# Two 3x3 convolutions as 64x64 TensorE tiles, with high and low input parts in their own tensors and the deviation taken on ScalarE

## The chip, the cores and the metric

One core of a Trainium2 chip. The metric is the device time of one launch in microseconds; the kernel before takes 73.79 us (median of two runs, 73.78 and 73.80). Lower is better.

## The reference, cut to what matters

The input is 8 images of 64 channels of 16x16 (N = 256 positions). Two attention layers come first and are not touched. Behind them:

```
# third stage: batch norm, relu, 3x3 conv, twice
xhat = (x - mean) * rsqrt(var + EPS);  out = relu(xhat * gamma0 + beta0)
out = conv3x3(out, E0 * sign(w0))          # padding 1, E0 = mean |w0|
out = relu(batch_norm(out, gamma1, beta1))
out = conv3x3(out, E1 * sign(w1)) + x
# fourth stage: quaternion whitening
cov of 4 groups of 16 channels over all positions, Cholesky, triangular solve,
a 4x4 weight per channel, bias
```

## The kernel before, in words

A tile has 128 partitions: 64 channels of image group g = 0 in partitions 0 to 63, of g = 1 in 64 to 127 (`lanes(g)`). Each group has four images, called quarters q = 0 to 3, side by side in the free dimension, 256 columns each. All engines have their own instruction list, in the order of the text, tied by semaphores; nothing is reordered by a planner.

Stage three for n = 0, 1. A small matmul (`combine`, L742) brings the `bn_stats` of both groups together in two goes, three quarters and then the last; VectorE (DVE) makes mean and variance of it (`mv`, L1038), GpSimd (POOL) raises the variance to -0.5 (`rstd`, L407). Each input value is then split into a high fp16 part and a low fp16 part (value minus high part), since the weights, +-1 times a power of two in bf16 (`taps`), are exact. `conv_in[n][g]` is a tensor for one group with 128 partitions: the high part in the group's own 64 (`lanes(g)`), the low part in the other 64, and a border of zeros around each image (18x18), set by four POOL memsets (L344, L387). So a convolution is, for each quarter and each of 9 taps, one matmul for each group with 128 rows, 64 weight columns and 256 moving columns, read through the padded window (L753): 72 matmuls a convolution, the two groups side by side in the column halves of the array. `conv(n, q)` waits for both parts of the quarter and goes through the quarters one after another.

How the parts come about: for q = 0, DVE makes `z0 = (x - mean) * gamma'` (L1042) without waiting for `rstd`; behind `rstd`, ScalarE (ACT) makes the high part of group 0 (L521, 64 partitions), DVE the line `act32` (L999), the high part of group 1 (L1001) and both low parts (L1005 twice). For q = 1 to 3, POOL first makes the scale and shift (`bn_s`, `bn_b`, L410 to L414), ACT the activation `act32` (L534, or L531) and one high part of 64 partitions (L538), DVE the other high part (L1014, L1017) and one low part (L1023), POOL the other low part (L423).

DVE takes `bn_stats` of each finished quarter of the first convolution (L1029). In the second one, PE puts a small matmul (`pb_pivot`, L826) behind the first quarter, from which ACT makes `npre` (L543) and four `xc` (L547); DVE adds result and shortcut to `yc` (L1077); PE transposes `yc` (L778, two PSUM banks in turn, `transposed(0)` and `(1)` between taps 5 and 6 of the last quarter), ACT copies the transposes (`yt`, L552), and `gram` (L786) multiplies them. A chain of small steps on DVE, POOL and ACT, with matmuls on a constant (`keep_warm`, L597, counts in `WARM`) beside it, ends in the last matmuls (L861) and the two stores.

ACT loads one table set at its start (L443) and uses Exp, Ln, Sign, Relu and Identity of it.

Of the kernel before, what the change touches and what calls it, by code (L numbers as in the profile page):

```python
# [15 lines left out]
F16 = mybir.dt.float16  # L16
BF16 = mybir.dt.bfloat16
U32 = mybir.dt.uint32
# [4 lines left out]
P = 128  # L23
B, C, H, W = 8, 64, 16, 16
G = 2
# [16 lines left out]
WP = W + 2  # L42
# [7 lines left out]
WARM = (4, 13, 2, 9, 3, 15)  # L50
# [68 lines left out]
def build(nc, x, attn_w, params, consts, select, conv_w, out):  # L119
    with ExitStack() as ctx:  # L120
# [32 lines left out]
        tap_all = sb("tap_all", [P, G, C])  # L153
# [12 lines left out]
        z0 = [sb(f"z0{n}", [P, N]) for n in range(2)]  # L166
# [4 lines left out]
        conv_in = [[sb(f"conv_in{n}{g}", [P, PAIRS, H + 2, WP], F16) for g in range(G)] for n in range(2)]  # L171
# [33 lines left out]
        pb_yt = banks[4:6]  # L205
# [15 lines left out]
        pads_set = sem("pads_set")  # L221
# [25 lines left out]
        act_out, hi0_out, hi1_out = sem("act_out"), sem("hi0_out"), sem("hi1_out")  # L247
        hi1_dve, hi1_first = sem("hi1_dve"), sem("hi1_first")
        lo0_out, lo1_out, lo1_first = sem("lo0_out"), sem("lo1_out"), sem("lo1_first")
        conv_mm, stats_out, z0_out = sem("conv_mm"), sem("stats_out"), sem("z0_out")  # L250
        base_out, last_stats, x_last = sem("base_out"), sem("last_stats"), sem("x_last")
        yc_out, pre_out, xc_out = sem("yc_out"), sem("pre_out"), sem("xc_out")
        yt_mm, yt_out = sem("yt_mm"), sem("yt_out")
# [56 lines left out]
        def padded(t, rows, q):  # L310

            return t[rows, q, 1:H + 1, 1:W + 1]
# [26 lines left out]
        def _(pool):  # L339

            zeroed = [t[:].rearrange("p b r w -> p (b r w)").bitcast(U32) for t in conv_in[0] + conv_in[1]]
# [32 lines left out]
            pool.wait_ge(pads_set, 1)  # L374
# [5 lines left out]
            for i in range(ITERS - 1):  # L380
                shifts(i + 1)
                pool.wait_ge(shift_out, i + 2)
                if PAIRS <= i + 3 < ITERS:
                    later_parts(i + 3)
                if 1 <= i < len(zeroed):
                    pool.wait_ge(part2_out, min(max(i + 4, PAIRS), ITERS))
                    nc.gpsimd.memset(zeroed[i], 0).then_inc(pads_set, 1)  # L387
                    pool.wait_ge(pads_set, i + 1)
# [6 lines left out]
            mh = kst[:, K_MH:K_MH + 1]  # L395
# [6 lines left out]
            for n in range(2):  # L402

                pool.wait_ge(var_out, n + 1)
                if n == 1:
                    pool.wait_ge(lo1_out, PAIRS - 1)
                nc.gpsimd.tensor_tensor(rstd[n][:], mv[n][:, 1:2], mh, ALU.pow).then_inc(rstd_out, 1)  # L407
                pool.wait_ge(rstd_out, n + 1)
                pool.wait_ge(z0_out, n + 1)
# [6 lines left out]
                for q in range(1, PAIRS):  # L416

                    pool.wait_ge(act_out, n * (PAIRS - 1) + q)
                    if q == 1:
                        pool.wait_ge(hi1_dve, n + 1)  # L420
                    else:
                        pool.wait_ge(hi1_out, n * (PAIRS - 2) + q - 1)
                    nc.gpsimd.tensor_tensor(padded(conv_in[n][1], lanes(0), q), img(act32[lanes(1), quarter(q)]),  # L423
                                            padded(conv_in[n][1], lanes(1), q), ALU.subtract).then_inc(lo1_out, 1)
            pool.wait_ge(lo1_out, 2 * (PAIRS - 1))
# [13 lines left out]
        def _(act):  # L439
# [71 lines left out]
            for n in range(2):  # L511
                if n == 1:
                    act.wait_ge(tap_mm, 1)
                    nc.scalar.activation(tap_all[:], pb_taps.unsqueeze(1).to_broadcast([P, G, C]),
                                         ACT.Identity).then_inc(tap_sum_out, 1)
                act.wait_ge(rstd_out, n + 1)
                act.wait_ge(z0_out, n + 1)
                act.wait_ge(pads_set, 4)
                beta = bn_t[n][:, 5:6]
                rows = lanes(0)  # L520
                nc.scalar.activation(padded(conv_in[n][0], rows, 0), img(z0[n][rows]), ACT.Relu,  # L521
                                     scale=rstd[n][rows], bias=beta[rows]).then_inc(hi0_out, 1)
                act.wait_ge(shift0_set, n + 1)
                for q in range(1, PAIRS):
                    src = xs[LAYERS][:, quarter(q)] if n == 0 else pb_conv[0][q][:, 0:N]
                    if n == 1:

                        act.wait_ge(lo0_out, q + 1)
                        act.wait_ge(lo1_out, q)
                    if n == 1 and q == 1:  # L530
                        nc.scalar.activation(act32[:, quarter(q)], src, ACT.Relu, scale=bn_s[n][:],  # L531
                                             bias=bn_b[n][:], accum_out=act_sum[:]).then_inc(act_out, 1)
                    else:
                        nc.scalar.activation(act32[:, quarter(q)], src, ACT.Relu, scale=bn_s[n][:],  # L534
                                             bias=bn_b[n][:]).then_inc(act_out, 1)
                    g, hi_out = (0, hi0_out) if q == 1 else (1, hi1_out)
                    rows = lanes(g)
                    nc.scalar.activation(padded(conv_in[n][g], rows, q), img(src[rows]), ACT.Relu,  # L538
                                         scale=bn_s[n][rows], bias=bn_b[n][rows]).then_inc(hi_out, 1)
# [6 lines left out]
            for q in range(PAIRS):  # L546
                nc.scalar.activation(xc[:, quarter(q)], xs[LAYERS][:, quarter(q)], ACT.Identity,  # L547
                                     bias=npre[:]).then_inc(xc_out, 1)

            for q in range(PAIRS):  # L550
                act.wait_ge(yt_mm, q + 1)
                nc.scalar.activation(yt[:, 2 * q:2 * q + 2],  # L552
                                     pb_yt[q % 2][:, 0:2 * P].rearrange("p (k g c) -> p k g c", k=2, g=G),
# [25 lines left out]
        def _(pe):  # L579
# [168 lines left out]
            def conv_taps(n, q, some):  # L748
                for k in some:
                    dy, dx = divmod(k, 3)  # L750
                    for g in range(G):

                        last = mm(img(pb_conv[n][q][lanes(g), 0:N]), taps[n][:, k, :],  # L753
                                  conv_in[n][g][:, q, dy:dy + H, dx:dx + W],
                                  start=(k == 0), stop=(k == TAPS - 1))
                if k == TAPS - 1:
                    last.then_inc(conv_mm, 1)

            def inputs_ready(n, q):

                pe.wait_ge(lo0_out, n * PAIRS + q + 1)
                if q == 0:
                    pe.wait_ge(lo1_first, n + 1)
                else:
                    pe.wait_ge(lo1_out, n * (PAIRS - 1) + q)

            def conv(n, q):
                inputs_ready(n, q)
                conv_taps(n, q, range(TAPS))

            def transposed(q):

                pe.wait_ge(yc_out, q + 1)
                if q >= 2:
                    pe.wait_ge(yt_out, q - 1)
                for k in range(2):
                    col = (2 * q + k) * P
                    last = nc.tensor.transpose(pb_yt[q % 2][:, k * P:(k + 1) * P], yc[:, col:col + P], ident)  # L778
# [27 lines left out]
            for q in range(PAIRS):  # L806
                conv(0, q)
# [6 lines left out]
            for k in range(TAPS):  # L814
# [3 lines left out]
            pe.wait_ge(z0_out, 2)  # L818
            mm(pb_small[:, R_COL:R_COL + Q * Q], kst[:, K_REP:K_REP + P], kst[:, K_EPSN:K_EPSN + Q * Q],
               start=True, stop=False, skip_group_check=True)  # L820
            conv(1, 0)

            pe.wait_ge(tap_sum_out, 1)
            pe.wait_ge(act_out, PAIRS)
            pe.wait_ge(hi0_out, PAIRS + 2)
            mm(pb_pivot, tap_all[:].rearrange("p g c -> p (g c)"), act_sum[:],  # L826
               start=True, stop=True).then_inc(pivot_mm, 1)
            conv(1, 1)
            conv(1, 2)

            inputs_ready(1, PAIRS - 1)
            conv_taps(1, PAIRS - 1, range(0, 5))
            transposed(0)
            transposed(1)
            conv_taps(1, PAIRS - 1, range(5, TAPS))
            gram(0)
            transposed(2)
            gram(1)
            transposed(3)
            gram(2)  # L840
            gram(3)
# [24 lines left out]
        def _(dve):  # L866
# [128 lines left out]
            def first_inputs(n):  # L995

                if n == 1:
                    dve.wait_ge(lo1_first, 1)
                step(ve.tensor_scalar(act32[:, quarter(0)], z0[n][:], rstd[n][:], bn_t[n][:, 5:6],  # L999
                                      ALU.mult, ALU.add))  # L1000
                ve.tensor_scalar(padded(conv_in[n][1], lanes(1), 0), img(act32[lanes(1), quarter(0)]), 0.0, None,  # L1001
                                 ALU.max).then_inc(hi1_first, 1)
                for g, done, lo_out in ((1, (hi1_first, n + 1), lo1_first), (0, (hi0_out, n * PAIRS + 1), lo0_out)):
                    dve.wait_ge(*done)
                    ve.scalar_tensor_tensor(padded(conv_in[n][g], lanes(1 - g), 0),  # L1005
                                            img(act32[lanes(g), quarter(0)]), 0.0,
                                            padded(conv_in[n][g], lanes(g), 0),
# [193 lines left out]
```

## Time and profile before

| | us |
|---|---|
| median of two runs | 73.79 |
| profiled execution, own time | 74.02 |
| span of its profile | 72.2 |
| PE / DVE / ACT / POOL busy | 61.4 / 50.4 / 46.8 / 27.3 |
| first convolution, first matmul | 46.73 |
| second convolution, first matmul | 55.38 |
| end of the last `gram` | 63.17 |

The profile's times run from the start of the span; 1.8 us of the execution lie around it. A matmul's record is about 0.27 us long for 256 columns in bf16, while its followers start beside it, so a row that puts many matmuls together tells the rate and not the single duration. The fp32 matmuls have two records each.

### The profile page before, as it was taken

To read this page: it belongs to the slowest core of one execution; us is meant where nothing else is said; L and a number is where in the kernel's file an instruction comes from. 1 tells how busy PE (TensorE), PEld (TensorE's weight loads), DVE (VectorE), ACT (ScalarE), POOL (GpSimd) and SP (SyncE) were. 2 spreads that over 40 slices of the span, in tenths; PEclk is the share of its full clock that TensorE was granted. 3 is DMA by queue.
4 is the path that set the end of the run, shared out by engine and by line. 5 is a ranking of instruction groups with operands and counts; after the bars stand their busy time and mean duration, and the time that the engine had idled before them with its cause. 6 is when DMAs were issued, how large, how long until landed. Compare 5 with 4: busy or idle time off the path is not lost.

```text
span 72.2 us, 1594 instructions
## 1 busy us (share of the span) xinstructions
PE 61.4 (85%) x520; PEld 35.2 (49%) x520; DVE 50.4 (70%) x132; ACT 46.8 (65%) x137; POOL 27.3 (38%) x68
## 2 busy tenths in 40 slices
PE   5987865669998999997867999899997999999910
PEld 2243631334553536352523575387855887664400
DVE  0029799587787778786997546999679996277440
ACT  0610598939898998989995931991048995435440
POOL 7001507830574839472023074284052730006200
PEclk9999999999999999999999999999999999999999
DMA  0989920000000000000000000000000000000025
GB/s 2 219 256 213 347 104 0 0 0 0 0 0 0 14 0 0 0 5 5 0 0 0 9 0 0 0 0 0 9 0 0 0 0 0 9 0 0 0 93 197
DMA packets 2167, 2.67 MB, mean 37 GB/s; under 512 B 368, under 2 KB 1520, under 8 KB 2160
## 3 DMA queue, kind: packets, MB, share of 16 engines
q1 hardware_dynamic: 1872, 2.39, 10.8%
q10 hardware_dynamic: 288, 0.20, 0.8%
q8 instruction: 4, 0.07, 0.4%
q14 instruction: 3, 0.02, 0.1%
HBM read 2.06 MB, written 0.52 MB: 36 GB/s over the span
## 4 chain that ended last, share of the span: by engine, by line
PE 62%; DVE 11%; ACT 10%; POOL 8%; issue 5%; POOLq 0%; DVEq 0%
PE bank L597 14%; PE bank L753 13%; PE bank L697 9%; ACT bank L465 7%; PE bank L607 5%; DVE cut L910 4%; PE bank L631 4%; PE bank L678 3%; PE bank L742 3%; PE bank L778 2%; PE bank L663 2%; PE bank L668 2%; POOL cut L351 2%; POOL cut L354 2%; PE bank L786 1%
## 5 line engine op out<-in xcount | busy, mean ns | idle before, releaser
L465 ACT ACTIVATE bank<-bank,negmax 128x256 f32<-128x256 f32 x32 | 14.3, 447 | 1.2 <-DVE negmax L900 1.0
L597 PE MATMUL bank<-const-bfloat16-1.0 128*128 128x512 bf16 x51 | 13.9, 410 | 0.8 <-PEq L1187 0.8
L900 DVE TENSOR_REDUCE negmax<-bank 128x2 f32<-128x512 f32 x16 | 10.4, 684 | 1.3 <-PE bank L647 1.3
L753 PE MATMUL bank<-conv_in,taps 128*64 128x256 f16 x144 | 9.4, 278 | 0.6 <-DVE conv_in L1005 0.6
L478 ACT ACTIVATE probs<-bank 128x512 f32<-128x512 f32 x16 | 8.6, 590 | 0.6 <-PE bank L668 0.5
L697 PE MATMUL bank<-probs,vt 128*64 128x256 f32 x64 | 8.7, 391 | 0.0
L753 PEld LDWEIGHTS bank<-conv_in,taps 128*64 128x64 bf16 x144 | 7.4, 109 | 2.3 <-issue 1.2
L910 DVE TENSOR_SCALAR cut<-bank,prm 128x256 f32<-128x256 f32 x8 | 3.9, 482 | 6.4 <-PE bank L607 6.4
L597 PEld LDWEIGHTS bank<-const-bfloat16-1.0 128*128 128x128 bf16 x51 | 5.1, 106 | 6.6 <-issue 2.5
L351 POOL TENSOR_TENSOR cut<-cut 64x256 f32<-64x256 f32 x7 | 4.3, 610 | 6.1 <-DVE cut L910 4.9
L465 ACT ACTIVATION_READ_ACCUMULATOR bank<-bank,negmax 128x1 f32 x32 | 6.5, 204 | 0.0
L364 POOL TENSOR_TENSOR shift<-negmax,lntot 128x4 f32<-128x4 f32 x8 | 1.6, 203 | 12.9 <-ACT lntot L470 12.8
L607 PE MATMUL bank<-x,aw 128*128 128x256 f32 x16 | 6.1, 465 | 0.3 <-DMA x<-x_in 0.3
L924 DVE CAST qk<-bank 128x512 bf16<-128x512 f32 x8 | 5.5, 684 | 0.7 <-PE bank L617 0.7
L423 POOL TENSOR_TENSOR conv_in<-act,conv_in 64x256 f16<-64x256 f32 x6 | 4.5, 745 | 4.0 <-DVE conv_in L1014 2.7
L697 PEld LDWEIGHTS bank<-probs,vt 128*64 128x64 f32 x64 | 4.2, 136 | 2.1 <-issue 0.6
L647 PE MATMUL bank<-qk 64*128 64x256 bf16 x32 | 3.1, 274 | 2.1 <-DVE qk L924 2.1
L486 ACT ACTIVATE shift_t<-bank 128x256 bf16<-128x256 f32 x8 | 3.1, 384 | 2.6 <-PE bank L678 2.5
L678 PE MATMUL bank<-half,shift 128*128 128x128 f16 x16 | 2.3, 225 | 2.6 <-POOL shift L371 2.4
L354 POOL TENSOR_TENSOR cut<-cut 32x256 f32<-32x256 f32 x7 | 4.3, 610 | 0.5
L607 PEld LDWEIGHTS bank<-x,aw 128*128 128x128 f32 x16 | 2.6, 203 | 3.6 <-DMA x<-x_in 1.9
L1023 DVE TENSOR_TENSOR conv_in<-act,conv_in 64x256 f16<-64x256 f32 x6 | 3.9, 653 | 0.2
(134 smaller groups left out, 106.5 us busy)
## 6 DMA issues: line engine op xcount, KB each, us to landing
cw<-conv_w SPq DMA_DIRECT2D x2, 288.0 KB, 4.4
x<-x_in SPq DMA_DIRECT2D x4, 128.0 KB, 2.9
out<-res SPq DMA_DIRECT2D x2, 256.0 KB, 2.2
kst<-consts SPq DMA_DIRECT2D x1, 428.0 KB, 5.1
aw<-attn_w ACTq DMA_DIRECT2D x1, 128.0 KB, 2.6
aw<-attn_w SPq DMA_DIRECT2D x1, 128.0 KB, 4.3
half<-select SPq DMA_DIRECT2D x1, 96.0 KB, 3.1
kst<-consts SPq DMA_DIRECT2D x1, 64.5 KB, 4.0
```

Of the source, the lines that this page charges most:

```text
L351: nc.gpsimd.tensor_tensor(some, some, tops(some), ALU.subtract).then_inc(part1_out, 1)
L354: nc.gpsimd.tensor_tensor(some, some, tops(some), ALU.subtract).then_inc(part2_out, 1)
L423: nc.gpsimd.tensor_tensor(padded(conv_in[n][1], lanes(0), q), img(act32[lanes(1), quarter(q)]), padded(conv_in[n][1], lanes(1), q), ALU.su ...
L465: nc.scalar.activation(part, part, ACT.Exp, bias=negmax[:, i % 2, n:n + 1], accum_out=total[:, i % 2, n:n + 1]).then_inc(total_out, 1)
L478: nc.scalar.activation(probs[:, i % 2, g], pb_t[g][:].rearrange("p (t n) -> p t n", t=CH), ACT.Exp).then_inc(exp_out, 1)
L597: mm(bank[:], filler, filled, start=True, stop=True)
L607: mm(proj(i), aw[:, w:w + P], x_of(i), start=True, stop=True).then_inc(proj_mm, 1)
L697: last = mm(mixed(i)[g * C:(g + 1) * C], vt[:, i % 2, t, g * C:(g + 1) * C], probs[:, i % 2, g, t, :], start=(t == 0 and i < ITERS - 1), s ...
L753: last = mm(img(pb_conv[n][q][lanes(g), 0:N]), taps[n][:, k, :], conv_in[n][g][:, q, dy:dy + H, dx:dx + W], start=(k == 0), stop=(k == TAP ...
L900: ve.tensor_reduce(negmax[:, i % 2, g * CH:(g + 1) * CH], pb_s[(2 * i + g) % 3][:].rearrange("p (t n) -> p t n", t=CH), AX.X, ALU.max, neg ...
L910: ve.tensor_scalar(cut[:, i], proj(i), prm[:, bias:bias + 1], None, ALU.add).then_inc(part0_out, 1)
L924: ve.tensor_copy(qk[:, i].rearrange("p o n -> p (o n)"), pb_rep[:]).then_inc(qk_out, 1)
```

## The change

- `conv_in` goes, with its border and the four memsets. In its place `hi[n]` and `lo[n]`, fp16, 128 partitions (both groups), images of 16x16 without border.
- A tap is four matmuls of 64 rows and 64 columns a quarter: high and low part, each for both groups. The window is cut to the part of the image that the tap reaches (`shifted` on the input, `kept` on the output): 16x16, 15x16, 16x15 or 15x15. The middle tap comes first. Even quarters write to the partitions of their own group, odd quarters to those of the other, so that an even and an odd quarter together use all four 64x64 tiles. `conv_steps` walks two lists of 36 taps (q = 0 then 2; q = 1 then 3), the odd one `LEAD` = 5 behind: 41 steps, 144 matmuls.
- ACT makes `rstd` as Exp(-0.5 * Ln(variance)); POOL's power goes. For q = 0 and 1 ACT makes the whole high part at once from `zn` (for n = 0, q = 1 POOL makes `zn`), DVE the line and the low part; for q = 2 and 3 ACT makes `act32`, DVE both parts. POOL has no low parts any more.
- The sum for the pivot now comes from the odd quarter's high part activation; the pivot is two 64x64 matmuls behind step 18; two of the four `xc` go to POOL.
- All four transposes, into four banks, and then all four `gram` stand behind the second convolution.
- Fillers ahead of the convolutions: 13 to 6 and 9 to 4.

```diff
-WARM = (4, 13, 2, 9, 3, 15)
+WARM = (4, 6, 2, 4, 3, 15)
+LEAD = 5
...
-            nc.gpsimd.memset(zeroed[0], 0).then_inc(pads_set, 1)
...
-                nc.gpsimd.tensor_tensor(rstd[n][:], mv[n][:, 1:2], mh, ALU.pow).then_inc(rstd_out, 1)
+                if n == 0:
+                    nc.gpsimd.tensor_scalar(zn[0][:, 1], xs[LAYERS][:, quarter(1)], mv[0][:, 0:1], bn_t[0][:, 4:5],
+                                            ALU.subtract, ALU.mult).then_inc(z_pool, 1)
...
-                    nc.gpsimd.tensor_tensor(padded(conv_in[n][1], lanes(0), q), img(act32[lanes(1), quarter(q)]),
-                                            padded(conv_in[n][1], lanes(1), q), ALU.subtract).then_inc(lo1_out, 1)
+            pool.wait_ge(pre_out, 1)
+            for q in (1, 3):
+                nc.gpsimd.tensor_scalar(xc[:, quarter(q)], xs[LAYERS][:, quarter(q)], npre[:], 1.0,
+                                        ALU.add, ALU.mult).then_inc(xc_pool, 1)
...
+                act.wait_ge(var_out, n + 1)
+                nc.scalar.activation(lnvar[n][:], mv[n][:, 1:2], ACT.Ln).then_inc(lnvar_out, 1)
+                act.wait_ge(lnvar_out, n + 1)
+                nc.scalar.activation(rstd[n][:], lnvar[n][:], ACT.Exp, scale=-0.5).then_inc(rstd_out, 1)
                 act.wait_ge(rstd_out, n + 1)
+                for q in range(2):
+                    act.wait_ge(z_out, 1 if n == 0 else q + 2)
...
+                    if n == 1 and q == 1:
+                        nc.scalar.activation(out_hi, zn[n][:, q], ACT.Relu, scale=rstd[n][:], bias=bn_t[n][:, 5:6],
+                                             accum_out=act_sum[:]).then_inc(hi_act, 1)
+                    else:
+                        nc.scalar.activation(out_hi, zn[n][:, q], ACT.Relu, scale=rstd[n][:],
+                                             bias=bn_t[n][:, 5:6]).then_inc(hi_act, 1)
                 act.wait_ge(shift0_set, n + 1)
+                for q in range(2, PAIRS):
...
+                    nc.scalar.activation(act32[:, quarter(q)], src, ACT.Relu, scale=bn_s[n][:],
+                                         bias=bn_b[n][:]).then_inc(act_out, 1)
...
+            order = [4] + [k for k in range(TAPS) if k != 4]
+            def conv_tap(n, q, part, k):
+                tap = order[k]
+                dy, dx = tap // 3 - 1, tap % 3 - 1
+                if k == 0:
+                    inputs_ready(n, q, part)
+                for g in range(G):
+                    to = 1 - g if q % 2 else g
+                    last = mm(img(pb_conv[n][q][lanes(to), 0:N])[:, kept(dy, H), kept(dx, W)],
+                              taps[n][lanes(g), tap, :],
+                              (hi, lo)[part][n][lanes(g), q, shifted(dy, H), shifted(dx, W)],
+                              start=(part == 0 and k == 0), stop=(part == 1 and k == TAPS - 1),
+                              skip_group_check=True)
...
+            def conv_steps(n, steps):
+                runs = [[(q, part, k) for q in range(first, PAIRS, 2) for part in range(2) for k in range(TAPS)]
+                        for first in range(2)]
+                for at in steps:
+                    if at < len(runs[0]):
+                        conv_tap(n, *runs[0][at])
+                    if at >= LEAD:
+                        conv_tap(n, *runs[1][at - LEAD])
...
+            conv_steps(1, range(pivot_at))
             pe.wait_ge(tap_sum_out, 1)
+            pe.wait_ge(hi_act, 4)
+            for g in range(G):
+                last = mm(pb_pivot[lanes(g)], tap_all[lanes(0)], act_sum[lanes(0)], start=True, stop=True)
+            last.then_inc(pivot_mm, 1)
+            conv_steps(1, range(pivot_at, STEPS))
+            for q in range(PAIRS):
+                transposed(q)
+            for q in range(PAIRS):
+                gram(q)
             keep_warm(WARM[4])
...
+            def first_line(n, q):
+                ve.tensor_scalar(act32[:, quarter(q)], zn[n][:, q], rstd[n][:], bn_t[n][:, 5:6],
+                                 ALU.mult, ALU.add).then_inc(line_out, 1)
+            def first_low(n, q):
+                dve.wait_ge(line_out, 2 * n + q + 1)
+                dve.wait_ge(hi_act, 2 * n + q + 1)
+                ve.scalar_tensor_tensor(flat(lo, n, q), act32[:, quarter(q)], 0.0, flat(hi, n, q),
+                                        ALU.max, ALU.subtract).then_inc(lo_out, 1)
+            def later_inputs(n, q):
+                dve.wait_ge(act_out, 2 * n + q - 1)
+                ve.tensor_copy(flat(hi, n, q), act32[:, quarter(q)]).then_inc(hi_dve, 1)
+                dve.wait_ge(hi_dve, 2 * n + q - 1)
+                ve.tensor_tensor(flat(lo, n, q), act32[:, quarter(q)], flat(hi, n, q),
+                                 ALU.subtract).then_inc(lo_out, 1)
```

DVE's order for n = 0: line 0, line 1, low 0, low 1, a small step, both parts of q = 2, a small step, both parts of q = 3, then the statistics of quarters 0 to 3 with four small steps between. For n = 1: `zn` of q = 0 and 1 (out of PSUM), line 0, low 0, line 1, low 1, the parts of q = 2 and 3, then the four `yc`.

## Rows read from the trace of the kernel before

**Rows 1.** The page: the chain that ended last, share of the span by engine

```profile
PE 62%; DVE 11%; ACT 10%; POOL 8%; issue 5%; POOLq 0%; DVEq 0%
```

**Rows 2.** The chain of waits in order of time: start us, us, what

```profile
41.21 1.02 PE bank L697 x8
...
43.66 2.86 PE bank L597 x13
...
46.73 4.71 PE bank L753 x72
...
52.62 0.39 DVE mv L1038
...
53.08 0.56 POOL rstd L407
...
55.38 1.22 PE bank L753 x18
56.59 0.31 PE bank L826 x2
...
59.72 0.61 PE bank L778 x4
...
62.72 0.45 PE bank L786 x8
```

**Rows 3.** Timeline, 42 to 54 us: start us, us, engine, line, idle before

```profile
43.77 0.38 DVE L1038 BATCH_NORM_AGGREGATE mv<-bank 128x2 f32<-128x48 f32 x1 [0.52 <-PE bank L742]
44.18 0.41 DVE L1042 TENSOR_SCALAR z<-x,mv,bn_t 128x256 f32<-128x256 f32 x1
...
44.87 0.60 ACT L521 ACTIVATE conv_in<-z,bn_t,rstd 64x256 f16<-64x256 f32 x1 [1.74 <-POOL rstd L407]
...
45.64 0.60 ACT L534 ACTIVATE act<-x,bn_b,bn_s 128x256 f32<-128x256 f32 x1 [0.17 <-POOL bn_b L414]
46.15 0.59 ACT L538 ACTIVATE conv_in<-x,bn_b,bn_s 64x256 f16<-64x256 f32 x1
46.51 0.29 DVE L1014 CAST conv_in<-act 64x256 f16<-64x256 f32 x1
...
46.70 0.96 PEld L753 LDWEIGHTS bank<-conv_in,taps 128*64 128x64 bf16 x18 [0.68 <-issue]
...
46.84 0.42 DVE L1023 TENSOR_TENSOR conv_in<-act,conv_in 64x256 f16<-64x256 f32 x1
...
50.92 0.99 DVE L1029 BATCH_NORM_STATS2 stats<-bank 128x6 f32<-128x256 f32 x2
```

**Rows 4.** Timeline, 51.4 to 64 us

```profile
52.90 0.28 ACT L514 ACTIVATE tap_all<-bank 128x128 f32<-128x128 f32 x1 [3.80 <-PE bank L815]
53.03 0.55 DVE L1042 TENSOR_SCALAR z<-bank,mv,bn_t 128x256 f32<-128x256 f32 x1
...
59.75 0.48 DVE L1077 SCALAR_TENSOR_TENSOR yc<-bank,emean,xc 128x256 f32<-128x256 f32 x1
60.12 0.66 ACT L552 ACTIVATE yt<-bank 128x256 f32<-128x256 f32 x2 [0.19 <-PE bank L778]
...
61.42 0.31 PEld L786 LDWEIGHTS bank<-yt 128*64 128x64 f32 x8 [0.17 <-issue]
```

**Rows 5.** Groups by line and shape: busy us, mean ns of one

```profile
L470 ACT ACTIVATE lntot<-total 128x4 f32<-128x4 f32 x8 | 1.6, 206 | 0.3
...
L531 ACT ACTIVATION_READ_ACCUMULATOR act<-bank,bn_b,bn_s 128x1 f32 x1 | 0.2, 192 | 0.0
```

**Rows 6.** Timeline: two row tiles (17.5 to 18.2 us), PE

```profile
17.55 0.39 PE L663 MATMUL bank<-qk 64*128 64x256 bf16 x4
```

**Rows 7.** Timeline: four 64x64 tiles (67.7 to 70 us)

```profile
67.80 1.09 PE L861 MATMUL bank<-zc,final_w 64*64 64x256 f32 x16
```

**Rows 8.** Timeline of POOL: a memset of the border and what follows it

```profile
24.55 0.64 POOL L387 MEMSET conv_in<- 128x648 uint32 x1
26.05 0.20 POOL L364 TENSOR_TENSOR shift<-negmax,lntot 128x4 f32<-128x4 f32 x1 [0.86 <-ACT lntot L470]
```

More of the change, by code:

```diff
@@ L41 @@
 TAPS = 9
-WP = W + 2
 HALF = 512
@@ L152, in build @@
         act_sum = sb("act_sum", [P, 1])
-        tap_all = sb("tap_all", [P, G, C])
+        tap_all = sb("tap_all", [P, C])
         nxm = sb("nxm", [P, 1])
@@ L204, in build @@
         pb_e = banks[5]
-        pb_yt = banks[4:6]
+        pb_yt = banks[4:8]
         pb_gram = banks[1]
@@ L513, in _ @@
                     act.wait_ge(tap_mm, 1)
-                    nc.scalar.activation(tap_all[:], pb_taps.unsqueeze(1).to_broadcast([P, G, C]),
-                                         ACT.Identity).then_inc(tap_sum_out, 1)
-                act.wait_ge(rstd_out, n + 1)
[L517 to L522, printed above, removed]
+                    nc.scalar.activation(tap_all[:], pb_taps, ACT.Identity).then_inc(tap_sum_out, 1)
@@ L523, in _ @@
                 act.wait_ge(shift0_set, n + 1)
-                for q in range(1, PAIRS):
+                for q in range(2, PAIRS):
+                    if n == 1:
+                        act.wait_ge(lo_out, q + 1)
                     src = xs[LAYERS][:, quarter(q)] if n == 0 else pb_conv[0][q][:, 0:N]
[L526 to L539, printed above, removed]
@@ L545, in _ @@
             act.wait_ge(pre_out, 1)
-            for q in range(PAIRS):
+            for q in range(0, PAIRS, 2):
                 nc.scalar.activation(xc[:, quarter(q)], xs[LAYERS][:, quarter(q)], ACT.Identity,
@@ L746, in combine @@
                     last.then_inc(comb_mm, 1)
[L748 to L756, printed above, removed]
-                    last.then_inc(conv_mm, 1)
@@ L759, in inputs_ready @@
[L759 to L769, printed above, removed]
+            order = [4] + [k for k in range(TAPS) if k != 4]
+            def inputs_ready(n, q, part):
+                if part == 1:
+                    pe.wait_ge(lo_out, n * PAIRS + q + 1)
+                elif q < 2:
+                    pe.wait_ge(hi_act, 2 * n + q + 1)
+                else:
+                    pe.wait_ge(hi_dve, 2 * n + q - 1)
@@ new lines, in conv_tap @@
+            def conv_tap(n, q, part, k):
[10 more added lines that the diff above has]
+                              skip_group_check=True)
+                if part == 1 and k == TAPS - 1:
+                    last.then_inc(conv_mm, 1)
@@ L776, in transposed @@
                 for k in range(2):
                     col = (2 * q + k) * P
-                    last = nc.tensor.transpose(pb_yt[q % 2][:, k * P:(k + 1) * P], yc[:, col:col + P], ident)
+                    last = nc.tensor.transpose(pb_yt[q][:, k * P:(k + 1) * P], yc[:, col:col + P], ident)
                 last.then_inc(yt_mm, 1)
@@ L805, in _ @@
             pe.wait_ge(x_last, 1)
-            for q in range(PAIRS):
-                conv(0, q)
+            conv_steps(0, range(STEPS))
             pe.wait_ge(eps1_set, 1)
@@ L817, in _ @@
             keep_warm(WARM[3])
-            pe.wait_ge(z0_out, 2)
+            pe.wait_ge(z_out, 2)
             mm(pb_small[:, R_COL:R_COL + Q * Q], kst[:, K_REP:K_REP + P], kst[:, K_EPSN:K_EPSN + Q * Q],
                start=True, stop=False, skip_group_check=True)
-            conv(1, 0)
+            pivot_at = 2 * TAPS
+            conv_steps(1, range(pivot_at))
             pe.wait_ge(tap_sum_out, 1)
[L824 to L841, printed above, removed]
+            pe.wait_ge(hi_act, 4)
[7 more added lines that the diff above has]
+                gram(q)
             keep_warm(WARM[4])
@@ L993, in _ @@
             dve.wait_ge(kst_in, 16)
[L995 to L1007, printed above, removed]
-                                            ALU.max, ALU.subtract).then_inc(lo_out, 1)
@@ L1068, in _ @@
                 else:
-                    high_parts(1, 2)
-                    low_part(1, 2)
-                    high_parts(1, 3)
-                    low_part(1, 3)
+                    first_low(1, 0)
+                    first_line(1, 1)
+                    first_low(1, 1)
+                    for q in range(2, PAIRS):
+                        later_inputs(1, q)
             for q in range(PAIRS):
                 dve.wait_ge(conv_mm, PAIRS + q + 1)
-                dve.wait_ge(xc_out, q + 1)
+                dve.wait_ge(xc_pool if q % 2 else xc_out, q // 2 + 1)
                 ve.scalar_tensor_tensor(yc[:, quarter(q)], pb_conv[1][q][:, 0:N], emean[:, 1:2],
```

91 lines of the change are left out of this document (36 added, 55 removed).

## Prediction

> **What bounds the kernel now.** I read the page first, then the chain of waits in order of time, then the timeline of the stretch that the change touches, 43 to 64 us. The chain lies on PE for 62% of the span [rows 1], but that is not yet a reason why PE is the bound there: fillers are PE work too. Ahead of the first convolution the chain runs through 13 fillers, 2.86 us from 43.66, and the 72 matmuls start at 46.73 [rows 2]. Beside these fillers mean and variance are there at V0 = 43.77 + 0.38 = 44.15 [rows 3]. So 2.58 us pass between the variance and the first matmul. Ahead of the second the chain shows the same stretch without the cover: `mv` ends at V1 = 53.01, POOL's power takes 0.56, the first matmul comes at 55.38 [rows 2], which is 2.37 us. What is behind both waits is making the input, first the power, then small pieces on 64 partitions. The convolutions themselves go at the rate of the columns: 18 weight loads, nine pairs, in 0.96 us [rows 3], 0.107 us a pair, and 256 columns at 2.4 GHz are 0.107.
>
> So I work from V0 to the end of the first convolution's statistics, and from V1 to the end of the last `gram`. What stands ahead and behind is unchanged.
>
> **The rate of a step.** Before, 36 pairs of matmuls with 128 rows do a convolution. After, 41 steps do it, 31 of them with four matmuls. The work in the array is the same; the gain does not come from here, and all hangs on the four running abreast. Two row tiles do: four matmuls of 64 rows and 256 columns in two pairs take 0.39 [rows 6], one duration of 0.27 and one follower at 0.12; in turn they would take 0.27 + 3 x 0.107 = 0.59. Four 64x64 tiles do in fp32: 16 records in 1.09, 0.068 each [rows 7], where two column tiles take 1.02 for 8, 0.128 each [rows 2]. Loads: 8 of 64 columns, with their matmuls, take 0.31 [rows 4], at most 0.039 each, so four take at most 0.155; as the last one's own duration is in there, the rate is better, and I don't count them as a bound. From below a step takes its wider matmul, mostly 240 columns of 256, 0.100 us. From above it takes two pairs in turn, 0.215. I take **0.11**, by the four abreast and the pair's present 0.107.
>
> The Trainium skill says in "TensorE: Matmul & The Clock Gate", LDWEIGHTS, that a load lasts as long as its columns at 1.2 GHz, 0.053 us for 64 (an estimate from that page); four in turn would make a step 0.213. The row with 0.31 for 8 loads would then have to be 0.43, so loads into different tiles overlap at least in pairs, by this trace.
>
> **V0 to the statistics of the first convolution.**
> 1. The deviation: Ln and Exp at 0.21 each, as ACT's small Ln [rows 5], with three hand-overs of about 0.03: 0.48, where ACT now starts 0.72 behind V0, at 44.87 [rows 3]. No second table load: Ln, Exp and Relu already run on the set loaded once. `zn` on DVE takes 0.41 [rows 3] beside it and is hidden.
> 2. ACT's high part of q = 0 in one piece, 0.60 [rows 3], hand-over 0.04. First matmul at 44.15 + 0.48 + 0.60 + 0.04 = 45.27 instead of 46.73. Six fillers at 0.22 end at 44.98, out of the way.
> 3. Inputs behind it. ACT's pieces follow at 0.50 (45.64 and 46.15 [rows 3]): high q = 1 ends at 45.73, needed at step 5, 45.82. `act32` of q = 2 ends at 46.23. DVE's two lines and two low parts, 0.42 each, run from 44.66 to 46.36; low q = 0 is needed at step 9 (46.26; there at 45.9). Then DVE: small step 0.18, cast 0.29 and low part 0.42 for q = 2 [rows 3], small step, the same for q = 3, end 48.26. High q = 2 is needed at 47.25 (there 46.86), high q = 3 at 47.80 (there 47.80). No wait to speak of. POOL's z of q = 1 (about 0.48) is through before ACT wants it; its scale and shift are no longer ahead of anything early.
> 4. Steps: last start 45.27 + 40 x 0.11 = 49.67, last result 49.94, against 51.44 [rows 2].
> 5. What is late next: DVE. After 48.26 it has four statistics at 0.43 and four small steps, together 0.67: end 50.65. PE would allow 49.94 + 0.43 and a hand-over, 50.41. Before, the last statistic ended at 51.91 [rows 3]. **Saved: 1.26.** V1 becomes 51.75. A step may be 0.117 before PE is late again.
>
> **V1 to the last gram** (before: from 53.01 to 62.72 + 0.45 = 63.17, 10.16 [rows 2]).
> 1. ACT has `tap_all` ahead, 52.90 to 53.18 [rows 4], 0.17 behind V1 (on PE's matmuls, which move along); then Ln and Exp to 0.62, high q = 0 to 1.22, first matmul at V1 + 1.26 instead of 2.37. DVE's z out of PSUM ends at 0.57 [rows 4], hidden; PE's four fillers and one small matmul are through.
> 2. High q = 1 waits for ACT: 1.12 to 1.72, and its sum's read of 0.19 [rows 5], there at 1.95; step 5 would start at 1.81. All that follows on PE's list stands behind this wait: +0.14.
> 3. Steps 5 to 40 from 1.95, 35 x 0.11, and the pivot, 0.31 [rows 2]: last start 6.11, last result 6.38. DVE has all parts made by 4.4, ahead of each need (low q = 1 at 2.85, wanted at 2.94; high q = 3 at 3.9, wanted at 4.24).
> 4. `npre` and `xc` come at 3.8 to 5.2 on ACT and POOL, beside the steps; `yc` of q = 0 to 2 too. The transposes of 0 and 1 (0.61 inside the convolution before [rows 2]) now fill the gap while `yc` of q = 3 is made.
> 5. `yc` of q = 3: 0.48 [rows 4], its sum and hand-over, 6.99; transpose 0.46, 7.45; ACT's copy 0.42, 7.87; `gram` 0.49, V1 + 8.36. The six earlier transposes end by about 7.0, and ACT's copies follow at 0.28 (two in 0.66 [rows 4]), so neither is late. **Saved: 10.16 - 8.36 = 1.80.**
>
> **At nothing:** the memsets. They lie in POOL's gaps: one ends at 25.19, and POOL then still waits 0.86 for ACT [rows 8]; the other two lie alike. Less work of POOL beside DVE: not counted (0 to 0.3). Two `xc` on POOL: hidden by the second half of the steps; with the cover gone they would cost 0.5.
>
> **Sum:** 74.02 - 1.26 - 1.80 = 70.96 for the profiled execution. It is 0.23 above the median of the runs, so **70.7** in the median; I say 70.8 for the waits at the edge.
>
> **Rivals.**
> A. *The four tiles go two by two* (loads or results in turn). For it: no row here has four bf16 tiles, and the bf16 step is half as long as the fp32 one. Against it: rows 6 and 7. A step is 0.215. First convolution 45.27 + 8.60 + 0.27 = 54.14, statistic to 54.61: +2.70. Second: V1 + 1.26 + 8.60 + 0.58 + 1.98 = 12.42: +2.26. Time 78.8. It decides from a step of about 0.153 on: there the first half gives 0.23 away and the second saves that much.
> B. *Cut windows write slowly.* Six of nine taps now write runs of 15 in rows of 16, and no matmul of this trace writes PSUM other than in one run. Bounds from below: nothing; from above the fp32 rate, two passes, 0.19 for 225 columns. One of the two quarters in a step has such a tap in 8 of 9 steps, so the mean is (8 x 0.19 + 0.11) / 9 = 0.18. First: 45.27 + 7.20 + 0.74 = 53.21, +1.30; second 1.26 + 7.20 + 0.58 + 1.98 = 11.02, +0.86. Time 75.9, slower. This is a rule of the Trainium skill: "PSUM - Partial Sum Buffer", Specifications, says that an access pattern that is not contiguous slows matmuls significantly, the lines being 8 bytes. By it the time would be near that of B; a run of 15 breaks a line only at its ends, which is why I hold it to be dear in few cases.
> C. *The inputs hold the steps up.* DVE makes both parts of q = 2 and 3 alone now. For it: high q = 3 comes just in time in the first convolution, q = 1 late in the second. Against it: POOL is nearly idle there. Each wait delays both lists: 0.5 to 0.8 in each convolution. Time 72.2.
>
> **Chances.** Forecast 0.74 (70.0 to 71.8: steps of 0.10 to 0.125, in which the second half moves by 0.35 and 0.55 and the first by 0 and 0.35, and 0.4 for hand-overs); C 0.12 (71.8 to 73.5); B, or a step between 0.14 and 0.18, 0.07; A 0.07. The range is 69.9 to 73.8: it leaves out A and B and a little below. Faster by over 2% (under 72.3; about what a measurement tells from no change): 0.74 and a good fifth of C, 0.77. Slower by over 2% (over 75.3): A and most of B, 0.12. Within: 0.11.
>
> **What would show it.** Right: first matmuls about 1.1 us behind the variance in both convolutions; 144 matmuls in 4.5 to 4.8 us; the last of the four statistics following on DVE without a wait for PE; about 2 us from the last matmul of the second convolution to the end of `gram`; one table load. Wrong: convolutions of 6 us and more (A, B), and these differ: in B the middle tap and the two with whole rows would still step at 0.11; PE waiting inside a convolution for DVE or ACT (C).

## The result, and the profile after

The changed kernel takes 70.78 us in the median of 11 runs (70.55 to 72.15). The kernel before takes 74.62 in 10 runs made beside them (73.44 to 76.41). The ratio is 0.958, with a 95% interval of 0.954 to 0.962. In a second session it was 70.68 against 74.41, ratio 0.955 (0.950 to 0.961). Medians in this document are over all runs of a kernel, ratios over its undisturbed runs alone, so a ratio can lie off the quotient of the medians and order two kernels the other way.

The profiled execution takes 70.80, its span 69.0. First the page's chain by engine, which answers to [rows 1]:

```profile
PE 55%; ACT 12%; DVE 11%; POOL 11%; issue 5%; POOLq 1%; DVEq 0%; ACTq 0%
```

PE's share fell from 62 to 55%, and ACT's and POOL's rose. On the chain before lay 9.95 us of fillers, and now 3.80 us. Of what left it, 2.86 stood ahead of the first convolution, where the making of inputs shows instead; 3.29 stood in the tail behind `gram`, where the chain now runs over DVE and POOL beside the fillers, and which got no shorter. Then the chain of waits in order of time, from the variance of the first batch norm to the last `gram`, which answers to [rows 2]:

```profile
43.63 0.39 DVE mv L1029
...
44.11 1.37 POOL zn L405
...
45.56 0.61 ACT hi L523
...
46.22 4.11 PE bank L760 x100
...
50.33 1.15 PE bank L735 x8
...
51.50 0.39 DVE mv L1029
...
51.91 0.55 DVE zn L1034
...
52.55 0.61 ACT hi L523
...
53.20 4.64 PE bank L760 x142
57.84 1.03 PE bank L785 x8
58.88 1.09 PE bank L793 x32
```

The first variance is there at V0 = 43.63 + 0.38 = 44.01, the second at V1 = 51.89 (the chain's pieces end up to 0.01 later than the rows of the timeline). The last `gram` ends at 59.97, and 9.03 us of the span follow, as many as before. Between the first variance and the first convolution there is one line that the prediction had hidden: POOL's `zn`. The timeline answers to [rows 3] and shows it at work:

```profile
44.04 0.41 DVE L1034 TENSOR_SCALAR zn<-x,mv,bn_t 128x256 f32<-128x256 f32 x1
44.10 0.20 ACT L509 ACTIVATE lnvar<-mv 128x1 f32<-128x1 f32 x1 [1.10 <-DVE mv L1029]
44.11 1.36 POOL L405 TENSOR_SCALAR zn<-x,mv,bn_t 128x256 f32<-128x256 f32 x1 [1.31 <-DVE mv L1029]
...
44.57 0.60 ACT L523 ACTIVATE hi<-zn,bn_t,rstd 128x256 f16<-128x256 f32 x1
...
45.31 1.51 PE L760 MATMUL bank<-hi,taps 64*64 64x256 f16 x25 [0.46 <-ACT hi L523]
...
45.50 0.41 DVE L999 TENSOR_SCALAR act<-zn,rstd,bn_t 128x256 f32<-128x256 f32 x1 [0.45 <-POOL zn L405]
45.56 0.60 ACT L523 ACTIVATE hi<-zn,bn_t,rstd 128x256 f16<-128x256 f32 x1 [0.40 <-POOL zn L405]
...
46.33 1.09 ACT L531 ACTIVATE act<-x,bn_b,bn_s 128x256 f32<-128x256 f32 x2 [0.17 <-POOL bn_b L412]
...
50.37 0.43 DVE L1020 BATCH_NORM_STATS2 stats<-bank 128x6 f32<-128x256 f32 x1 [0.18 <-PE bank L760]
```

Read the brackets: at 45.50 and 45.56 both DVE and ACT have idled for 0.40 to 0.45 because of the same instruction, and ACT's next piece at 46.33 waits for POOL's scale and shift, which stood in line behind it. The last statistic has waited 0.18 for PE: at the end PE sets the pace, not DVE.

The stretches between these times show the place of the gain (us; before from [rows 2] and [rows 3]):

| stretch | predicted | before | after |
|---|---|---|---|
| V0 to first matmul | 1.12 | 2.58 | 1.30 |
| V0 to V1 | 7.60 | 8.86 | 7.88 |
| V1 to first matmul | 1.26 | 2.37 | 1.31 |
| V1 to the end of `gram` | 8.36 | 10.16 | 8.08 |
| saved, first and second half | 1.26 + 1.80 | | 0.98 + 2.08 |

Both make 3.06. The halves missed by 0.28 each, in opposite directions. V0 itself came 0.14 sooner, for which no run shows a cause; with 0.02 of rounding and of the ends it makes the 3.22 between the two profiled executions.

### The profile page after: what moved, and what is told of

Its sections match the earlier page's. It is cut to its first block, busy times and chain, and to the rows that moved or that the text cites. A ratio compares the mean times of both kernels' runs of the same rounds, so it can differ in the third digit from the quotient of the medians.

```text
span 69.0 us, 1828 instructions
## 1 busy us (share of the span) xinstructions
PE 58.2 (84%) x654; PEld 34.5 (50%) x654; DVE 47.4 (69%) x129; ACT 42.9 (62%) x133; POOL 21.8 (32%) x59
## 3 DMA queue, kind: packets, MB, share of 16 engines
q1 hardware_dynamic: 1872, 2.39, 11.0%
## 4 chain that ended last, share of the span: by engine, by line
PE 55%; ACT 12%; DVE 11%; POOL 11%; issue 5%; POOLq 1%; DVEq 0%; ACTq 0%
PE bank L760 13%; PE bank L690 9%; ACT bank L458 8%; PE bank L590 6%; PE bank L600 5%; PE bank L624 4%; DVE cut L908 3%; PE bank L735 3%; PE bank L671 3%; POOL zn L405 2%; PE bank L656 2%; PE bank L661 2%; POOL cut L355 2%; POOL cut L358 2%; ACT hi L523 2%
## 5 line engine op out<-in xcount | busy, mean ns | idle before, releaser
L590 PE MATMUL bank<-const-bfloat16-1.0 128*128 128x512 bf16 x39 | 11.2, 419 | 0.8 <-PEq L1177 0.8
L760 PE MATMUL bank<-hi,taps 64*64 64x225 f16 (+2 forms) x144 | 7.3, 268 | 0.8 <-ACT hi L523 0.8
L760 PE MATMUL bank<-lo,taps 64*64 64x225 f16 (+2 forms) x144 | 7.0, 266 | 0.0
L760 PEld LDWEIGHTS bank<-hi,taps 64*64 64x64 bf16 x144 | 6.0, 107 | 1.9 <-issue 0.9
L590 PEld LDWEIGHTS bank<-const-bfloat16-1.0 128*128 128x128 bf16 x39 | 3.9, 108 | 5.2 <-issue 2.5
L760 PEld LDWEIGHTS bank<-lo,taps 64*64 64x64 bf16 x144 | 6.4, 108 | 0.0
```

The costliest lines, as they stand in the source:

```text
L590: mm(bank[:], filler, filled, start=True, stop=True)
L760: last = mm(img(pb_conv[n][q][lanes(to), 0:N])[:, kept(dy, H), kept(dx, W)], taps[n][lanes(g), tap, :], (hi, lo)[part][n][lanes(g), q, shi ...
```

## The experiments

Each is one edit of the changed kernel, one of them on top of another. They are read from V0 on: only the two probes touch what lies ahead of it, and V0 lay anywhere between 43.48 and 46.51.

**POOL's z of quarter 1 goes to DVE.**

```diff
-                if n == 0:
-                    nc.gpsimd.tensor_scalar(zn[0][:, 1], xs[LAYERS][:, quarter(1)], mv[0][:, 0:1], bn_t[0][:, 4:5],
-                                            ALU.subtract, ALU.mult).then_inc(z_pool, 1)
...
-                for q in range(1 + n):
+                for q in range(2):
```

> VectorE makes the second quarter's z of the first convolution itself, right behind the first one's; GpSimd's 1.36 us operation goes. Theory (the late z holds ScalarE, and through it the odd list and the scale and shift): ScalarE's second high part starts near 45.1 instead of 45.56, the odd list starts 0.4 us earlier, VectorE's casts of the later quarters 0.26 earlier, and the first convolution ends 0.25 to 0.3 us earlier; time 70.4 to 70.6. Rival (VectorE is the bound of this stage): its 0.41 more pushes the last statistic back, time 70.8 to 71.2.

Measured: 69.92 in 6 runs (69.83 to 71.34) beside 74.14 of the kernel before, ratio 0.944 (0.940 to 0.947). The chain of waits of its profiled execution:

```profile
43.10 0.39 DVE mv L1024
...
44.04 0.61 ACT hi L518
...
44.78 4.64 PE bank L755 x126
...
50.60 0.39 DVE mv L1024
```

The first convolution now takes 4.64 from its first matmul, where it had a hole ahead of 46.22 and took 5.02 (45.31 to 50.33). V0 to V1 is 50.99 - 43.48 = 7.51, 0.37 less than 7.88; V1 to the end of `gram` is 8.08 as it was. So the POOL instruction is what the first half lost. The time fell by 0.5 more than that, and all of that half microsecond lies ahead of V0 (43.48 against 44.01), where the edit has nothing. Two runs side by side on one chip were to part the two.

> The changed kernel itself once more, beside z_on_dve_again on the same chip, to part the gain of the edit from what lies ahead of it. Both theories: 70.5 to 71.0 and ratio 0.954 to 0.962 against the kernel before; from the variance to the end of the last gram 15.96 as in its first profile (to 0.05).

> Theory: the edit is worth what the stage shows, 0.37 to 0.38 between the variance and the second variance (7.51 against 7.88), and the 0.5 ahead of it belongs to the run and not to the edit: ratio 0.4 to 0.7% below that of the changed kernel run beside it. Rival: the earlier start comes with the edit (instructions gone from POOL's list, other code placement): ratio 1.1 to 1.4% below, and the first projection's matmuls again at 487 and 379 ns where the changed kernel has 765 and 635.

Measured: the changed kernel 70.68 (six runs), ratio 0.955 (0.950 to 0.961); with z on DVE 71.06 (six runs), ratio 0.952 (0.945 to 0.960). The stages repeat: 15.96 from V0 to the end of `gram` in the one (44.02 to 59.98), and in the other V0 to V1 is 7.51 once more. The ratios lie 0.34% apart, 0.25 us of 74.41, near the 0.37 of the stage, but their intervals overlap: the stage shows the gain, the total alone doesn't. The rival, an earlier start that comes with the edit, did not come back, with V0 at 45.34; but that execution took 71.77 and another of the same kernel 70.11, so one V0 doesn't rule it out. The 0.34% lies nearer the theory's 0.4 to 0.7% than the rival's 1.1 to 1.4%. Why the first of these runs started 0.5 sooner stays open.

**What POOL's z costs, and why.** Two probes: the kernel with two more instructions on POOL in a stretch where it is free, on the same 128x256 fp32.

```diff
+            nc.gpsimd.tensor_scalar(probe[:, 0], x_of(ITERS - 1), bn_t[0][:, 4:5], 1.0,
+                                    ALU.subtract, ALU.mult).then_inc(probe_out, 1)
+            nc.gpsimd.tensor_scalar(probe[:, 1], x_of(ITERS - 1), bn_t[0][:, 5:6], bn_t[0][:, 4:5],
+                                    ALU.subtract, ALU.mult).then_inc(probe_out, 1)
```

> Two more operations on GpSimd at about 38.9 us, while it has nothing else to do, on the shape of the z operation (128x256 fp32): first with one per-partition scalar and a constant, then with two per-partition scalars; VectorE does small work or none beside them. Theory (two per-partition scalars are what makes it long): 0.48 us and then about 1.3 us. Rival (VectorE's operations on SBUF beside it stretched it): about 0.5 us both. The time of the kernel stays within 0.3 us of the changed one either way.

The timeline of POOL; the first line is an addition that the kernel has there anyway (a scalar operand and 1.0):

```profile
39.68 0.48 POOL L393 TENSOR_SCALAR base<-x,prm 128x256 f32<-128x256 f32 x1 [0.27 <-POOL shift L377]
40.25 1.15 POOL L397 TENSOR_SCALAR probe<-x,bn_t 128x256 f32<-128x256 f32 x1
41.40 1.22 POOL L399 TENSOR_SCALAR probe<-x,bn_t 128x256 f32<-128x256 f32 x1
...
45.43 1.35 POOL L413 TENSOR_SCALAR zn<-x,mv,bn_t 128x256 f32<-128x256 f32 x1 [1.25 <-DVE mv L1037]
```

One scalar operand fewer takes off 0.07, and the other place 0.13 (1.35 against 1.22; there DVE's `zn` doesn't run beside it, and it reads other data). Neither is what separates 1.35 from 0.48. What the slow ones have in common is the subtraction. A second probe replaced the two operations, with both scalars kept:

```diff
+            nc.gpsimd.tensor_scalar(probe[:, 0], x_of(ITERS - 1), bn_t[0][:, 5:6], bn_t[0][:, 4:5],
+                                    ALU.add, ALU.mult).then_inc(probe_out, 1)
+            nc.gpsimd.tensor_scalar(probe[:, 1], x_of(ITERS - 1), bn_t[0][:, 5:6], bn_t[0][:, 4:5],
+                                    ALU.mult, ALU.subtract).then_inc(probe_out, 1)
```

> Two more operations on GpSimd at about 39 us as in the first probe, both with two per-partition scalars of the same tile: first add then multiply, then multiply and subtract. Theory (subtraction is what makes such an operation long): about 0.5 to 0.6 us, then about 1.2. Rival (not the operation but the scalars' tile or the second scalar): about 1.2 both.

```profile
41.44 0.55 POOL L397 TENSOR_SCALAR probe<-x,bn_t 128x256 f32<-128x256 f32 x1
41.97 1.23 POOL L399 TENSOR_SCALAR probe<-x,bn_t 128x256 f32<-128x256 f32 x1
```

Add and multiply take 0.55, multiply and subtract 1.23: the subtraction costs GpSimd some 0.7 here, wherever it stands. A z made by adding the negated mean might thus stay on POOL; it wasn't tried.

**The four tiles two by two.** One list instead of two, so that each quarter follows the last in program order and two tiles have work at a time:

```diff
-                runs = [[(q, part, k) for q in range(first, PAIRS, 2) for part in range(2) for k in range(TAPS)]
-                        for first in range(2)]
+                run = [(q, part, k) for q in range(PAIRS) for part in range(2) for k in range(TAPS)]
...
-                    if at < len(runs[0]):
-                        conv_tap(n, *runs[0][at])
-                    if at >= LEAD:
-                        conv_tap(n, *runs[1][at - LEAD])
+                    conv_tap(n, *run[at])
```

> The same 144 matmuls a convolution, quarter behind quarter, so that two tiles run side by side and never four: 72 steps in place of 41. Theory (four tiles do run abreast, a step of four takes about 0.105 us as one of two does): the first convolution takes 72 x 0.105 = 7.6 us, the second 7.9 with the pivot, time 76.0 to 77.0. Rival (the tiles were not abreast and the gain has other sources): no more than 0.5 us slower than the changed kernel.

Measured: 74.78 (one run), 4.0 above the changed kernel, and less than expected. The chain gives the first convolution 6.64:

```profile
45.36 6.64 PE bank L760 x144
```

72 pairs at 0.107 and the last result would be 7.9. The missing 1.2 is in the timeline of PE, where the first quarter meets the second:

```profile
46.91 0.30 PE L760 MATMUL bank<-hi,taps 64*64 64x256 f16 x2
47.01 0.27 PE L760 MATMUL bank<-lo,taps 64*64 64x225 f16 x2
47.04 0.27 PE L760 MATMUL bank<-hi,taps 64*64 64x225 f16 x2
```

The high parts at 46.91 belong to the second quarter, the low parts at 47.01 to the first, which stands ahead of it in the list. Matmuls of the other two tiles start some four pairs early, at each of three borders: 3 x 4 x 0.107 = 1.3.

**Cut windows without the shift to the side.** All nine taps at dx = 0: the same number of matmuls, each with whole rows and one contiguous run. This kernel leaves out the shift to the side, so it computes another result; only its time is of use.

```diff
-                dy, dx = tap // 3 - 1, tap % 3 - 1
+                dy, dx = tap // 3 - 1, 0
```

> All taps read and write rows of 16 (the shift to the side is left out, so 6 of 9 taps compute something else); windows are 16x16 or 15x16. Theory (the columns set the rate, cut rows cost nothing of their own): a step grows from 0.103 to about 0.106, the convolutions are 0 to 0.15 us longer each, time 70.7 to 71.1. Rival (cut rows write slowly): the convolutions get shorter by 0.2 us or more each, time under 70.4.

```profile
53.18 4.63 PE bank L760 x142
```

70.77 (one run), and the second convolution takes 4.63 for 4.64 with cut rows. Cut windows cost nothing; they save nothing either.

**Both parts before a quarter starts.** The quarter waits for its low part as well, as it did when both parts lay in one tensor:

```diff
-                if part == 1:
+                if part == 0:
                     pe.wait_ge(lo_out, n * PAIRS + q + 1)
+                elif part == 1:
+                    return
```

> A quarter's first matmul waits for its low part too, as before the change, and nothing else is touched. Theory (much of the gain is that a quarter starts on its high part alone): the first convolution starts near 46.3 instead of 45.3 and ends 0.5 to 0.7 us later, since its odd list was late anyway; the second starts 0.7 us later and ends 0.5 to 0.7 later; time 71.8 to 72.3. Rival (VectorE's chain sets the end of both, so the early start is given back): within 0.2 us of the changed kernel.

```profile
44.66 0.39 DVE mv L1031
...
47.43 3.98 PE bank L762 x127
...
53.07 0.39 DVE mv L1031
...
55.44 4.84 PE bank L762 x105
```

The first matmul comes at V0 + 2.38, which is nearly the 2.58 of before, the second convolution's at V1 + 1.98. V0 to V1 is 8.41 (+0.53), V1 to the end of `gram` 8.94 (+0.86), together 1.39. Of what was undone singly, the four tiles aside, this weighs most. Of the delay of 1.08 in the first half, half is made up again by V1.

**The power back on POOL,** on the kernel with z on DVE:

```diff
+                nc.gpsimd.tensor_tensor(rstd[n][:], mv[n][:, 1:2], kst[:, K_MH:K_MH + 1], ALU.pow).then_inc(rstd_out, 1)
...
-                nc.scalar.activation(lnvar[n][:], mv[n][:, 1:2], ACT.Ln).then_inc(lnvar_out, 1)
-                act.wait_ge(lnvar_out, n + 1)
-                nc.scalar.activation(rstd[n][:], lnvar[n][:], ACT.Exp, scale=-0.5).then_inc(rstd_out, 1)
```

> On the kernel in which VectorE makes both z: the deviation again by GpSimd's power (0.56 us) instead of ScalarE's Ln and Exp. Theory (Ln and Exp gain 0.15 to 0.2 us in front of the first convolution; in front of the second, z out of PSUM takes as long, so nothing there): first matmul 1.45 behind the variance instead of 1.30, the second unchanged at about 1.32; time 0.1 to 0.2 above that kernel. Rival (worth as much in both): 0.3 to 0.4 above.

```profile
45.10 0.73 POOL rstd L404
...
46.74 3.98 PE bank L753 x134
...
52.91 0.56 POOL rstd L404
...
54.20 4.64 PE bank L753 x142
```

First matmuls at V0 + 1.71 and V1 + 1.42 where z on DVE alone had 1.30 and 1.32; 0.24 of the first and 0.10 of the second reach the end of the half, 0.34 in all. The power was not the heart of the old wait.

**The fillers back at 13 and 9.**

```diff
-WARM = (4, 6, 2, 4, 3, 15)
+WARM = (4, 13, 2, 9, 3, 15)
```

> 13 and 9 fillers ahead of the convolutions as before, instead of 6 and 4. Theory (the fillers now stand in the way of the earlier start): the first convolution starts near 46.4 instead of 45.3, and the odd list after five more steps near 46.95 instead of 46.2, so it ends 0.7 us later; the second starts 0.4 to 0.5 later; time 71.7 to 72.2. Rival (the fillers lie beside the making of the inputs): no change.

```profile
45.00 2.86 PE bank L590 x13
47.86 3.92 PE bank L760 x138
...
53.69 1.97 PE bank L590 x9
...
55.78 1.86 PE bank L760 x59
```

Both convolutions start right behind their fillers, so the fillers are the wait now (ahead of the second, one small matmul stands between). From V0 = 45.49 to the end of `gram` it is 16.79, 0.83 above the changed kernel. Cutting them was no tidying: with an input ready 1.3 behind the variance they would have eaten a good quarter of the gain.

**Two transposes early,** as before the change:

```diff
-            conv_steps(1, range(pivot_at, STEPS))
-            for q in range(PAIRS):
+            conv_steps(1, range(pivot_at, STEPS - 4))
+            transposed(0)
+            transposed(1)
+            conv_steps(1, range(STEPS - 4, STEPS))
+            for q in range(2, PAIRS):
                 transposed(q)
```

> Transposes of quarters 0 and 1 ahead of the last four steps of the second convolution, as the kernel before had them, all else as changed. Theory (the prediction's step: they fill a gap of PE at the end): the last four steps end later by the transposes' own time, 0.5 to 0.6, and the gap behind them is idle in their place; 0.4 to 0.6 us slower from the second variance to the end of gram (8.08 becomes 8.5 to 8.7). Rival: ACT's copies of the four transposes are what ends last, and with two of them early the end comes no later than now, 8.0 to 8.15.

```profile
57.53 0.59 PE bank L785 x4
58.11 0.56 PE bank L760 x8
...
58.70 0.50 DVE yc L1070 x2
...
59.24 0.44 PE bank L785 x2
59.68 1.08 PE bank L793 x32
```

71.50 in 4 runs, ratio 0.968 (0.962 to 0.974). V1 to the end of `gram` is 8.78, 0.70 more and 0.08 over the theory's range. The transposes put 0.59 in front of the last steps, and PE then stands idle from 58.67 to 59.24 while DVE makes the last `yc`: the gap that the changed kernel fills.

## Why it came out so, step by step

*The rate of a step held.* In the second convolution 41 steps take 4.64 less the last result's 0.27, over 40 intervals 0.109 with the pivot in it, for 0.11 in the sum. The row that the prediction read as eight loads "with their matmuls" holds the loads alone; the step shows all the same that four loads are no bound. Rivals A and B fall by the runs: two by two the convolution takes 6.64, and cut rows cost nothing. By the rule of the Trainium skill ("PSUM - Partial Sum Buffer", Specifications) that a pattern which is not contiguous slows matmuls significantly, the second convolution should differ between cut and whole rows; it is 4.64 and 4.63.

*The wait behind the variance held in kind,* at 1.30 and 1.31 for 1.12 and 1.26. In the first half the deviation by Ln and Exp, one high part and the start went as written; ACT's start behind `mv` took 0.09 for 0.03, and PE's first start behind the high part 0.14 for 0.04. The sum of point 1 was itself 0.03 short: two of 0.21 and three of 0.03 are 0.51. In the second half a step was named wrongly. DVE's z out of PSUM, which was to be hidden, is what ACT waits for:

```profile
52.55 0.60 ACT L523 ACTIVATE hi<-zn,bn_t,rstd 128x256 f16<-128x256 f32 x1 [0.20 <-DVE zn L1034]
```

The deviation is there at V1 + 0.46 for 0.62, while z ends at 0.57 as counted and the high part starts behind it at 0.66.

*The step that failed* is the sentence in point 3 of the first half that POOL's z of q = 1, at about 0.48, is through before ACT wants it. The price was that of an addition on the same tile. It took 1.36 and ended at 45.47, where ACT wanted it at 45.16 (45.56 less its idle 0.40). High q = 1 was ready at 46.16 instead of 45.73, and the odd list began at 46.22, 0.9 behind the even one, where the five steps would have been 0.55. The kernel with z on DVE gives the price: 0.37. Its V0 to V1 of 7.51 is within 0.09 of the 7.60 predicted. PE waiting inside a convolution was the prediction's own sign of rival C, and 144 matmuls in 5.02 lie outside its 4.5 to 4.8. Rival C, inputs that hold the steps up, is thus true of the first convolution, at a smaller size than it was given and by another engine: POOL, not DVE's parts of q = 2 and 3. Of those, one wait of 0.21 for the high part of q = 3 is left.

*What ends the first half was named wrongly.* It should have been DVE's chain, with the last statistic following without a wait. But the four statistics and four small steps, begun at 48.57, end at 50.80, 2.23 with a wait for PE of 0.18 in them, where 2.39 had been counted. With z on DVE the last one waits for PE too:

```profile
49.47 0.43 DVE L1015 BATCH_NORM_STATS2 stats<-bank 128x6 f32<-128x256 f32 x1 [0.18 <-PE bank L755]
```

So PE is what is late next in both kernels, and an earlier start of its odd list goes through to V1.

*The second half was 0.28 better.* The wait for high q = 1 is there, but small: its sum's read ends at 53.74, the odd list starts at 53.79, and that is 0.58 behind the even one where five steps are 0.55. So 0.03 is lost there, not 0.14. The pivot, priced at 0.31 on the path, lies beside the taps:

```profile
55.12 0.16 PE L833 MATMUL bank<-act_sum,tap_all 64*64 64x1 f32 x1
55.12 0.27 PE L760 MATMUL bank<-hi,taps 64*64 64x256 f16 x1
```

The odd list starts at V1 + 1.90 for 1.95, the pivot's 0.31 goes, and 35 steps at 0.108 for 0.11 give 0.07: the last result comes at V1 + 5.95 for 6.38. The tail took back 0.15: transposes and `gram` of all four quarters follow without a gap, 1.03 and 1.09, 2.13 behind the last result instead of 1.98, because the four `gram` run in a row at the end and not one alone.

So the total hit because 0.28 was lost, where a POOL instruction was under-priced, and 0.28 gained, where the pivot lay beside the taps and the smaller terms nearly cancelled. That the two are alike is luck. So is the last tenth of the median: 0.23 was taken off the profiled execution and 0.07 added for waits, where the profile lies only 0.02 above the median and V0 came 0.14 sooner.

What the change brings comes in the first half from the stretch between variance and first matmul: 1.28 by the table, less 0.31 because the first convolution takes 5.02 from its first matmul and took 4.71 before [rows 2]. In the second half that stretch gives 1.06. The other 1.02 lies between the first matmul and the end of `gram`, 6.77 for 7.79: before, the pivot's 0.31 and 0.61 of transposes stood inside the convolution [rows 2]. Two transposes put back cost 0.70; the pivot was not put back by itself. The array's own work is hardly faster: 4.64 without POOL's z, for 4.71.

Of all kernels here the one with z on DVE has the lowest ratios against the kernel before, 0.944 and 0.952 in its two sessions; by its stage it beats the changed kernel by 0.37.

## What to carry to other kernels

Where two engines must make an input before a third can start, look at what the input waits for, piece by piece, and let the work begin on the first piece; undone by itself, that cost 1.39 of the 3.06 here. Look also for small work that stands inside a long run of the array; some 0.9 of the 3.06 came from there. Price an instruction that moves to another engine by a row of that engine with the same operation, not only the same shape, and list what stands behind it there: 0.9 us too little on a line taken as hidden cost 0.37 on the path. When the wait shortens, cut the fillers in the same edit, or they become the wait.

## What the hardware showed beyond that

- GpSimd's `tensor_scalar` on 128x256 fp32 took 0.48 and 0.55 with add and multiply, 1.15 to 1.23 when one of the operations was a subtraction, and 1.35 beside DVE's `zn`.
- Matmuls of one pair of tiles started ahead of older ones of the other pair, 46.91 before 47.01 in the kernel with two tiles. The Trainium skill ("TensorE: Matmul & The Clock Gate", section "Step-by-step: what each phase is for", under LDWEIGHTS) says that matmuls stay in program order and only weight loads are pulled ahead; the starts in this trace differ from that for matmuls into different tiles. The lists are so less tied to each other than `conv_steps` writes them: with z on DVE, where the high part is ready sooner, the odd one began at 45.18, 0.40 behind the even one at 44.78, which is less than the five steps of `LEAD`.
- A row of 15 columns took what a row of 16 takes. In the first steps of the changed kernel, where only two tiles work, the starts of the first quarter's matmuls in one of them, read singly from the trace, are:

```
start us   moving columns     to the next start of the tile, us
45.311     256, one run       0.108
45.419     15 rows of 15      0.102
45.521     240, one run       0.102
45.623     15 rows of 15      0.101
45.724     16 rows of 15      0.110
```

So 225 columns in 15 rows cost as much as 240, and 240 in 16 rows as much as 256. The kernel with z on DVE gives the same, 0.101 to 0.102 and 0.110.
